# Gated cross-attention with an fp4 feed-forward: a reordered start, quantised rows transposed in two halves, and one group of scores moved

**Trace summary.** How to read it: one execution, slowest core, us unless ns; L and a number is a source line. 1 busy time by engine, 2 the same in 40 slices (tenths; PEclk the granted TensorE clock), 3 DMA queues, 4 the chain that set the end, 5 groups by cost and what they waited for, 6 DMA issues and landing times.

```text
span 2191.1 us, 47733 instructions
## 1 busy us (share of the span) xinstructions
PE 1966.0 (90%) x15944; PEld 1106.2 (50%) x15944; DVE 2002.3 (91%) x4988; ACT 1270.4 (58%) x3432; POOL 1383.5 (63%) x1507
## 2 busy tenths in 40 slices
PE   0245899999999999999999999999999999999986
PEld 0133455555555555555555555555555555555542
DVE  7999799999999899999999999999999899998984
ACT  3256566665666556665666556665656656665530
POOL 3225667676666666776767666776766666676641
PEclk9867999999999999999999999999999999999998
DMA  7013465665556555665556655556556655666442
GB/s 254 23 27 65 86 118 115 124 119 110 113 118 120 106 111 115 124 119 115 112 121 113 120 109 114 116 122 127 105 115 109 120 106 111 116 119 118 99 75 46
DMA packets 678406, 239.77 MB, mean 109 GB/s; under 512 B 623504, under 2 KB 654224, under 8 KB 678160
## 3 DMA queue, kind: packets, MB, share of 16 engines
q1 hardware_dynamic: 676393, 235.94, 54.5%
q10 hardware_dynamic: 1767, 0.78, 0.1%
HBM read 41.95 MB, written 16.78 MB: 27 GB/s over the span
## 4 chain that ended last, share of the span: by engine, by line
PE 29%; SPq 20%; DVE 18%; POOL 9%; issue 7%; DMA 6%; ACT 3%; POOLq 0%; DVEq 0%; ACTq 0%
SPq L534 9%; SPq L548 5%; PE ps_d L1434 5%; PE ps_f L1322 5%; PE ps_f L1323 4%; PE ps_f L1324 4%; POOL se L644 3%; DMA xqT<-xhl 3%; PE ps_d L1438 2%; POOL se L640 2%; SPq L495 2%; DVE se L1151 2%; DMA gp<-in_fside_BxSxS 2%; POOL neg L655 2%; DVE ph L1188 1%
## 5 line engine op out<-in xcount | busy, mean ns | idle before, releaser
L1322 PE MATMUL ps_f<-WGU,xqT 128*128 128x512 f16 (+1 forms) x1536 | 560.9, 365 | 18.4 <-DMA xqT<-xhl 14.4
L1323 PE MATMUL ps_f<-WGU,xqT 128*128 128x512 f16 (+1 forms) x1536 | 559.5, 364 | 0.0
L1324 PE MATMUL ps_f<-WGU,xqT 128*128 128x512 f16 (+1 forms) x1536 | 559.4, 364 | 0.0
L794 ACT ACTIVATE sg<-ps_f,un 128x256 f32<-128x256 f32 (+1 forms) x384 | 169.3, 454 | 554.9 <-PE ps_f L1324 553.7
L826 ACT ACTIVATE se<-se,nmax 128x120 f32<-128x120 f32 x1024 | 389.5, 386 | 0.7
L640 POOL TENSOR_TENSOR se<-se,gp 128x480 f32<-128x480 f32 x256 | 308.2, 1204 | 121.4 <-ACT se L826 121.4
L644 POOL TENSOR_TENSOR se<-se,rden 128x480 f32<-128x480 f32 x256 | 290.6, 1135 | 96.8 <-DVE rden L1181 74.8
L1434 PE MATMUL ps_d<-WD,ha 128*128 128x512 f16 x1408 | 326.4, 381 | 10.8 <-DMA ha<-hhl 10.8
L1151 DVE CUSTOM_DVE_ANT_0 se<-ps_s,neg 128x120 f32<-128x120 f32 x1024 | 221.7, 276 | 31.3 <-POOL neg L655 29.2
L1322 PEld LDWEIGHTS ps_f<-WGU,xqT 128*128 128x128 f16 x1536 | 151.0, 98 | 171.4 <-DMA xqT<-xhl 18.1
L1324 PEld LDWEIGHTS ps_f<-WGU,xqT 128*128 128x128 f16 x1536 | 151.1, 98 | 157.5 <-issue 6.0
(11 more groups left out here) (175 smaller groups left out, 4534.2 us busy)
## 6 DMA issues: line engine op xcount, KB each, us to landing
xin<-in_x SPq DMA_DIRECT2D x64, 256.0 KB, 3.0
qs<-qhi SPq DMA_DIRECT2D x512, 32.0 KB, 1.8
out_rows<-x SPq DMA_DIRECT2D x64, 256.0 KB, 3.2
qs<-qlo SPq DMA_DIRECT2D x256, 32.0 KB, 1.8
mraw<-in_mask_BxSxS_ik SPq DMA_DIRECT2D x64, 60.0 KB, 1.9
gp<-in_fside_BxSxS SPq DMA_DIRECT2D x64, 60.0 KB, 1.9
ks<-khi SPq DMA_DIRECT2D x128, 30.0 KB, 1.9
cx<-in_ctx SPq DMA_DIRECT2D x15, 240.0 KB, 3.5
```

The lines of the kernel that those rows point to most:

```text
L1322: mm(out_, a[0], b[0], start=first, stop=False)
L1323: mm(out_, a[0], b[1], start=False, stop=False)
L1324: return mm(out_, a[1], b[0], start=False, stop=last)
```

**Old kernel.**

- median of 3 runs: 2187.78 us
- profiled execution: 2192.93 us, span 2191.1 us
- TensorE matmul (PE) busy: 1966.0 us, 90%
- VectorE (DVE) busy: 2002.3 us, 91%
- ScalarE (ACT) busy: 1270.4 us, 58%
- GpSimd (POOL) busy: 1383.5 us, 63%
- granted TensorE clock, mean: 0.972

**Task.**

```python
def fp4_quant_dequant(x):                       # blocks of 16 along the last dim
    scale = jnp.maximum(jnp.max(jnp.abs(xb), axis=-1, keepdims=True) / 6.0, 1e-12)
    idx = jnp.searchsorted(_MID, jnp.abs(xb / scale))
    return (_GRID[idx] * jnp.sign(xb / scale) * scale).reshape(shape)

# attention, 16 heads of 32, keys and values from ctx (16, 120, 512)
q, k, v = ln(x) @ wq_k + wq_b, ctx @ wk_k + wk_b, ctx @ wv_k + wv_b
attn = softmax(q k^T / sqrt(32) + (1 - mask) * -1e9) * fside
x = x + tanh(g_xattn) * ((attn v) @ wo_k + wo_b)

# feed-forward, w_gate and w_up (1408, 512), w_down (512, 1408)
q4 = fp4_quant_dequant
hid = silu(q4(ln(x)) @ q4(w_gate).T) * (q4(ln(x)) @ q4(w_up).T)
x = x + tanh(g_ffn) * (q4(hid) @ q4(w_down).T)
```

**Patch.** There are three parts. At the start, VectorE finds all gate and up maxima before it splits the scales of `w_down`, and it, not GpSimd, makes the values of rows 0 and 1 of `w_down` (`down` of GpSimd is gone). In the tiles, the product of the quantised rows is two instructions, high and low, each followed by its own DMA transpose, and `f1(0)` takes its eight products with the high rows before its four with the low rows. In the step with `T.c == 1`, TensorE takes `scores(0)` after `f1(4)` instead of before.

```diff
-        XQ_N, HQ_N = 7, 12
+        XQ_N, HQ_N = 8, 12
...
-                if run == 1:
-                    done(nc.vector.tensor_tensor(both, grid3.unsqueeze(1).to_broadcast([P, 2, rows_, run * nb]),
-                                                 sp[:, :, :].unsqueeze(2).to_broadcast([P, 2, rows_, run * nb]),
-                                                 ALU.mult))
-                else:
-                    done(nc.vector.tensor_tensor(both[:, 0, :, :], grid3, over(sp[:, 0, :]), ALU.mult))
-                    after()
-                    done(nc.vector.tensor_tensor(grid3, grid3, over(sp[:, 1, :]), ALU.mult))
+                done(nc.vector.tensor_tensor(both[:, 0, :, :], grid3, over(sp[:, 0, :]), ALU.mult))
+                after()
+                done(nc.vector.tensor_tensor(grid3, grid3, over(sp[:, 1, :]), ALU.mult))
...
-                        sp.wait_ge(xq_step, A.at(XQ_N, XQ_N))
+                        sp.wait_ge(xq_step, A.at(XQ_N, XQ_N - 1))
                         hold()
                         if (A + -1).begun():
                             sp.wait_ge(f1_pe, (A + -1).at(NCH, NCH))
                             hold()
-                        sp.dma_start_transpose(xqT[:, :, :], xhl[:, :, :].rearrange("p s n -> p (s n)"))\
-                            .then_inc(xqt_in, 16)
+                        sp.dma_start_transpose(xqT[:, 0:KT, :], xhl[:, 0, :]).then_inc(xqt_hi, 16)
+                        sp.wait_ge(xq_step, A.at(XQ_N, XQ_N))
+                        hold()
+                        sp.dma_start_transpose(xqT[:, KT:2 * KT, :], xhl[:, 1, :]).then_inc(xqt_in, 16)
...
-            po.wait_ge(inv_ok, 1)
-            down(0); down(1)
             all_max(6, 4, 6)
...
+            inverses(d_scale, d_inv)
             vec.tensor_reduce(wmp[:, 6:7], d_scale, AX.X, ALU.max).then_inc(w_max, 1)
             ve.wait_ge(w_max, 5)
-            inverses(d_scale, d_inv)
...
-            pair_maxima(0); pair_maxima(1)
+            for c in range(NCH):
+                pair_maxima(c)
+            value(0)
...
+            vec.tensor_tensor(wmp[:, 4:6], wmx[:, 0:2], wmx[:, 2:4], ALU.max).then_inc(w_max, 1)
+            value(1)
             ve.wait_ge(w_all, 2)
-            factor(6, 7, True)
+            factor(6, 7, False)
             done(vec.tensor_scalar(d_fac, d_scale, wfa[:, 6:7], None, ALU.mult))
             scale_parts(d_fac, d_tmp, d_parts, 2)
...
-                        pe.wait_ge(xqt_in, F.at(16, 16))
+                        pe.wait_ge(xqt_hi, F.at(16, 16))
                     if m0 == 0 and (c >= 2 or (F + -1).begun()):
                         pe.wait_ge(hm_ok, F.at(NCH, c - 1))
+                    if c == 0:
+                        for m in range(KT):
+                            for s in range(2):
+                                mm(ps_f[0][:, 0:w2], xqT[:, m, :], wgu(0, w2)[:, 2 * m + s, :],
+                                   start=m + s == 0, stop=False)
+                        pe.wait_ge(xqt_in, F.at(16, 16))
+                        for m in range(KT):
+                            last = mm(ps_f[0][:, 0:w2], xqT[:, KT + m, :], wgu(0, w2)[:, 2 * m, :],
+                                      start=False, stop=m == KT - 1)
+                        last.then_inc(f1_pe, 1)
+                        return
...
-                def scores(u):
-                    if not steps_of(Q):
+                def scores(u, late=False):
+                    if not steps_of(Q) or u == 0 and late != (T.c == 1):
                         return
...
-                    output_projection(); weights(1); f1(2); f1(3); scores(0); f1(4); context_t(); scores(1)
+                    output_projection(); weights(1); f1(2); f1(3); scores(0); f1(4); scores(0, True); context_t(); scores(1)
```

More of the change, by code:

```diff
@@ L245, in program @@
         g_part = sem("g_part")
-        wv_ok, wd_ok, wa_ok, wz_step = sem("wv_ok"), sem("wd_ok"), sem("wa_ok"), sem("wz_step")
+        wd_ok, wa_ok, wz_step = sem("wd_ok"), sem("wa_ok"), sem("wz_step")
         wt_pe, wt_out = sem("wt_pe"), sem("wt_out")
@@ L275, in program @@
         xq_step, xq_abs, x_part = sem("xq_step"), sem("xq_abs"), sem("x_part")
-        xqt_in = sem("xqt_in")
+        xqt_hi, xqt_in = sem("xqt_hi"), sem("xqt_in")
         f1_pe, si_ok, hm_ok = sem("f1_pe"), sem("si_ok"), sem("hm_ok")
@@ L577, in all_max @@
                 pool.partition_all_reduce(wsc[:, a:b], wmp[:, a:b], P, RMAX).then_inc(w_all, 1)
[L579 to L582, removed]
             def low(i):
@@ L728, in magnitude @@
             def magnitude(k, a, v):
[L730 to L733, removed]
+                ac.wait_ge(wd_ok, k + 1)
                 if k:
@@ L1006, in _ @@
-            ve.wait_ge(w_all, 2)
-            factor(6, 7, True)
[L1008 to L1033, removed]
@@ L1034, in _ @@
-            done(vec.reciprocal(g_inv0, g_scale))
             def value(k):
-                if k >= KT + 2:
+                if k < 2:
+                    ve.wait_ge(inv_ok, 1)
+                elif k >= KT + 2:
                     ve.wait_ge(wz_step, 4 * (k - 2) + 2)
@@ L1058, in value, with pair_maxima @@
                     last.then_inc(wd_ok, 1)
+            def pair_maxima(c):
+                n = CH[c] * BLOCK // P * 2
+                ve.wait_ge(gu_in[c], 16 * n)
+                block_max(g_scale[:, c * 4 * XB:(c * 4 + n) * XB], wgu32(4 * c, n))
+            whole = 4 * XB * FULL
+            for c in range(NCH):
+                pair_maxima(c)
+            value(0)
+            done(vec.tensor_reduce(wmx[:, 0:2], g_scale[:, 0:whole].rearrange("p (c g x) -> p g c x", g=2, c=FULL),
+                                   AX.XY, ALU.max))
+            done(vec.tensor_reduce(wmx[:, 2:4], g_scale[:, whole:].rearrange("p (g x) -> p g x", g=2),
+                                   AX.X, ALU.max))
+            vec.tensor_tensor(wmp[:, 4:6], wmx[:, 0:2], wmx[:, 2:4], ALU.max).then_inc(w_max, 1)
+            value(1)
+            ve.wait_ge(w_all, 2)
+            factor(6, 7, False)
+            done(vec.tensor_scalar(d_fac, d_scale, wfa[:, 6:7], None, ALU.mult))
+            scale_parts(d_fac, d_tmp, d_parts, 2)
+            ve.wait_ge(small_in, 96)
+            ve.wait_ge(gate_t, 1)
+            for n, f in enumerate([RSQ / (W_MAX * X_FACTOR), 1.0 / (W_MAX * CTX_FACTOR), 1.0 / W_MAX]):
+                done(vec.tensor_scalar(un[:, n:n + 1], wsc[:, n:n + 1], f, None, ALU.mult))
+            done(vec.tensor_scalar(un[:, 3:4], wsc[:, 3:4], 1.0 / (W_MAX * ATT_FACTOR), tg[:, 0:1],
+                                   ALU.mult, ALU.mult))
+            done(vec.tensor_scalar(un[:, 6:7], wsc[:, 6:7], 1.0 / (W_MAX * W_MAX), tg[:, 1:2],
+                                   ALU.mult, ALU.mult))
+            done(vec.tensor_scalar(bcol[:, 0, :], bcol[:, 0, :], RSQ, None, ALU.mult))
+            done(vec.tensor_scalar(bvB[:, :], bvB[:, :], CTX_FACTOR, None, ALU.mult))
+            done(vec.tensor_scalar(boB[:, :], boB[:, :], tg[:, 0:1], None, ALU.mult))
+            ve.wait_ge(w_max, 6)
+            done(vec.tensor_scalar(g_scale, g_scale, 1.0 / 6.0, 1e-12, ALU.mult, ALU.max))
+            done(vec.reciprocal(g_inv0, g_scale))
             def down(r):
@@ L1239, in row_scales @@
                         if (A + -1).begun():
+                            ve.wait_ge(xqt_hi, (A + -1).at(16, 16))
                             ve.wait_ge(xqt_in, (A + -1).at(16, 16))
@@ L1512, in step @@
                     attend(1); weights(1); attend(2); attend(3); context_t(); output_projection(); f1(2)
-                    down(2, 8, IT); weights(2); keys_values(); f1(3); scores(0); f1(4); f1(5); scores(1)
+                    down(2, 8, IT); weights(2); keys_values(); f1(3); scores(0); scores(0, True); f1(4); f1(5); scores(1)
                     scores(2); scores(3); weights(3)
```

**Estimate beforehand.** It took TensorE to bound the steady part and VectorE the start: 20 + 11 - 7 = 24 us from the tiles and 5.5 from the start, off 2187.8, gave 2158 us, range 2146 to 2180.

**Effect.** Change in run time: +0.54%.

The changed kernel takes 2200.9 us (median of 6 runs, 2197.49 to 2210.74) against 2187.66 us for the kernel before (6 runs): a ratio of 1.0054, with a 95% interval of 1.0034 to 1.0074. It is slower by 13 us.

A forecast was written before the change was run, and what follows sets the result against it.

The forecast's parts named there:

- The first step that failed: Steady tiles: TensorE, busy 134.08 of 136 us, sets the pace, so its idle time is the gain; 24 us net.
- the 20 us that I counted: Step with T.c == 1: f1(4) ahead of scores(0) removes 20 of TensorE's 25.3 us waiting for query pieces.
- The second: f1(0) in the tiles: starting on the high half removes 11 of TensorE's 14.4 us waiting for transposed rows.
- The way to slower: If VectorE really paces the tiles, waits only move and late scores(0) adds some: 2200 us; slower had chance 0.04.
- the price of the second transpose: In the slower case, divided product and second transpose together add about 0.15 us to each of 64 tiles.
- The start, forecast at 5.5 us: Start of the kernel, paced by VectorE: first rounding comes at 71.5 us instead of 77.02, gaining 5.5 us.
- The step that I gave for it: Start: VectorE splits scales after GpSimd finishes; a scalar operation on 352 elements takes 0.34 us instead of 4.08.

The follow-up runs named there:

- the halves alone: Kernel before with only the quantised rows' product and transpose split in two and the high products first; 2208.64 us, ratio 1.0102.

**Why the prediction was wrong.**

I forecast 2158 us (2146 to 2180) and faster at 0.88. The kernel got slower, 2200.9 us.

**The main cause.** The change issues two DMA transposes of half the rows in place of one, and each holds SyncE's queue for about 1.2 us at the least, the half about as long as the whole (1.19 us for 512 columns, 1.23 for 1024). Once in four tiles, in what is called the key step here, the queue then has 24 copies of keys and queries to issue, at 0.6 us each, ahead of the mask. There the other engines wait for the queue: it is busy for 20 us in a row, and the mask term and the queries are what VectorE and TensorE wait for. The key step became 1.07 us longer, 33.80 us for 32.73. With the split product and the two half transposes alone on the old kernel the call took 2208.64 us against 2187.96; with the transpose ahead of the key step put back into one piece it took 2189.52; and the whole change with that one transpose put back took 2187.14 us against 2190.49 for the kernel before on that chip (ratio 1.0000, 0.9979 to 1.0021). The whole change with both transposes kept, but the mask issued ahead of the keys, took 2189.92 us, also no slower than the kernel before. The Trainium skill, Perfetto Trace Analysis, section DMA Instruction — HWDGE (DVE, Sync), says that the profiler's span of a DMA instruction on SyncE's queue covers the sequencer's generation of descriptors and not the move of the data; the trace agrees, with 1.2 us in the queue and 2.6 us to the landing. The Trainium skill, DMA: Bandwidth & Descriptors, section Issuing engines are not separate DMA queues, calls the sequencer's time to initiate a DMA usually small beside the DMA. Here it is nearly half of it, and the measurement decides.

**The first step that failed: TensorE sets the pace of the tiles, so its idle time is what can be gained.** TensorE was busy 134.08 of 136 us, but that is a busy share and not the chain that sets the length of a step. Its largest waits ended with a DMA that the queue had issued late, and the chain of work that ended last gave SyncE's queue (SPq) 20% of the span, 9% for the query copies alone (L534). These are its lines on the profile's page of the kernel before:

```profile
PE 29%; SPq 20%; DVE 18%; POOL 9%; issue 7%; DMA 6%; ACT 3%; POOLq 0%; DVEq 0%; ACTq 0%
SPq L534 9%; SPq L548 5%; PE ps_d L1434 5%; PE ps_f L1322 5%; PE ps_f L1323 4%; PE ps_f L1324 4%; POOL se L644 3%; DMA xqT<-xhl 3%; PE ps_d L1438 2%; POOL se L640 2%; SPq L495 2%; DVE se L1151 2%; DMA gp<-in_fside_BxSxS 2%; POOL neg L655 2%; DVE ph L1188 1%
```

I had them and summed only TensorE's waits; the time that a second transpose takes of this queue stood at nothing in my sum. With `scores(0)` moved behind `f1(4)` and nothing else, TensorE's wait for the queries fell from 25.3 to 3.3 us and the call took 2187.72 us against 2187.96, so the 20 us that I counted were worth nothing. The same queue also released VectorE, by the mask: that wait stayed at 25.0 us, against 29.2 before.

**The second: the first chunk begins on the high half while the low half is on its way, worth 11 us.** The wait did fall, with the halves alone from 14.4 to 3.2 us. But even with the key step's delay removed, the other steps were no shorter than before, 29.63, 29.67 and 30.68 us against 29.81, 29.58 and 30.50. So this gain too did not reach the time.

**The way to slower was named too weakly.** I gave 0.04 to the case in which TensorE is not the pacer, but put the pace on VectorE and the price of the second transpose at 0.15 us a tile together with the split product. The time that I named for it, 2200 us, came out almost exactly by luck, from another mechanism: the queue's 1.2 us, paid in the step where the others wait for the queue.

**The start, forecast at 5.5 us.** With the start alone changed the call took 2183.64 us against 2187.96, 4.3 us less, which is near the 5.5, but the trace does not show it where I forecast it: the first rounding came at 76.81 us and not at 71.5, against 77.02 before, 0.2 us ahead. The step that I gave for it did happen: VectorE's scalar operation on 352 elements took 4.08 us beside GpSimd and 0.35 after it. The Trainium skill, SBUF — State Buffer, section Terms, has VectorE and GpSimd share one port pair by a lock under which the loser waits; the trace agrees with its 12-fold time. Two readings were wrong. GpSimd was not multiplying then but subtracting on the attention weights (4.14 us each); the multiplications came from 53.31 us on. And I had the last gate and up weights land near 53 us; they landed at 58.1 in the kernel before, at 57.1 with the start alone, and at 63.8 in the one profiled execution of the changed kernel, which lost 6.3 us at the start by that. The 4 us from 53 to 57.1 are most of what is missing at the first rounding. So the nearness of 4.3 to 5.5 is in part luck, and where the 4.3 us arise is open.

**Why the halves alone lost more than the whole change.** The split product and its two transposes alone lost 21 us and the whole change 13. The start accounts for about 4 of these 8 us. For the rest the traces point to TensorE's clock: with the halves alone it fell eight times to its lower level between 300 and 2100 us, each time behind a wait of 2.2 to 3.4 us for the query copies, and in the whole change, which takes the scores later and waits 7.7 us in all for those copies in place of 45.2, it fell once. The timed runs agree, with a granted clock of 0.965 to 0.971 for the halves alone and 0.973 to 0.978 for the whole change. No run had the halves and the late scores without the start, so the shares of the two are an estimate.

**What to carry to other kernels.**

Price every DMA by the time that it holds the issuing queue, before its bandwidth or its landing: splitting one transfer to hide latency adds a whole issue, and costs most in the step where that queue already runs without a gap. Look at the queue in the rarest and fullest step of a period, not in the average one. And an idle time of the busiest engine is a gain only if the engine that ends it is not itself the pacer: ask what else the same late event releases.

**What the runs showed of the hardware.**

A DMA transpose held SyncE's queue for at least 1.19 us with 512 columns and 1.23 us with 1024, while from issue to landing it took 2.6 and 3.5 us (medians). Larger ones held it longer, 1.30 us with 1408 columns and 1.63 with 2048 at the least in the kernel before. The loads of the same weights came in at 160 GB/s in one profiled execution and 202 GB/s in another between 28 and 48 us, with the last landing at 63.8 us and at 58.1; the other traces lie between 56.9 and 60.2 us. Why is open. With the halves alone, waits of 2.2 to 3.4 us of TensorE were followed eight times by a granted clock of 0.50, its lower level, though not every such wait was; a fall cost about 1.7 us by the clock's rows.
